# One-hot target matrices of the gathered groups: one tensor-tensor comparison, or eight comparisons with a per-partition scalar

### What does this kernel compute?

```python
loops = jnp.arange(n_nodes, dtype=edge_index.dtype)
src = jnp.concatenate([edge_index[0], loops])
...
def _gcn_conv(x, src, dst, norm, W, b, n_nodes):
    xw = x @ W
    msg = xw[src] * norm[:, None]
    agg = jax.ops.segment_sum(msg, dst, num_segments=n_nodes)
    return agg + b
...
h = jax.nn.relu(_gcn_conv(x, src, dst, norm, W1, b1, n_nodes))
h = jax.nn.relu(_gcn_conv(h, src, dst, norm, W2, b2, n_nodes))
```

### Which lines change?

One VectorE operation that compares a broadcast iota (128 x 8 x 128) with eight broadcast columns of target numbers becomes eight operations, each of which compares the iota (128 x 128) with one column given as a per-partition scalar. The output, its type (bf16) and the waits stay; the semaphore is raised by the eighth.

```diff
@@ -816,8 +816,9 @@
                     kk = (r - 1) * NGATH + k
                     if kk >= 2:
                         eng.wait_ge(applied, gather_end(kk - 2))
-                    nc.vector.tensor_tensor(gathot[kk % 2][:, :, :], iota0[:, :].unsqueeze(1).to_broadcast([P, U, P]),
-                                            slo[:, GFIRST + k, :].unsqueeze(2).to_broadcast([P, U, P]), ALU.is_equal).then_inc(gathot_up, 1)
+                    for u in range(U):
+                        last = nc.vector.tensor_scalar(gathot[kk % 2][:, u, :], iota0[:, :], slo[:, GFIRST + k, u:u + 1], None, ALU.is_equal)
+                    last.then_inc(gathot_up, 1)
```

### What does the profiler show before the change?

One profiled execution on the slowest core, in us unless ns is written; L12 is line 12 of the kernel. 1 busy time (PEld: TensorE's weight loads), 2 busy tenths in 40 slices (PEclk: granted clock), 3 DMA queues, 4 the chain that ended last, 5 costly groups with the idle time before them and its releaser, 6 DMA issues. The chain is left out here.

```text
span 5488.2 us, 70591 instructions
## 1 busy us (share of the span) xinstructions
PE 3634.7 (66%) x25957; PEld 3245.1 (59%) x25957; DVE 1772.6 (32%) x4699; ACT 1192.7 (22%) x1798; POOL 2968.5 (54%) x2933
## 2 busy tenths in 40 slices
PE   4599986787588768875333333333577777778777
PEld 3477765776577667765332333333466677777777
DVE  6377662222422232224221212223522222222223
ACT  2344432000100000000222222223322222222223
POOL 1355553666555555553666666664255555555551
PEclk9899997888688878887665666666677767676676
DMA  2244433565355545553111111111211111111111
GB/s 77 78 150 153 148 136 121 191 203 181 124 190 190 178 144 189 189 179 123 31 33 34 34 35 34 34 34 25 62 34 34 34 34 34 34 34 34 34 33 28
DMA packets 188186, 503.16 MB, mean 92 GB/s; under 512 B 72138, under 2 KB 118474, under 8 KB 163914
## 3 DMA queue, kind: packets, MB, share of 16 engines
q1 hardware_dynamic: 97740, 331.80, 16.6%
q0 software_dynamic: 90112, 166.90, 13.2%
HBM read 397.36 MB, written 101.15 MB: 91 GB/s over the span
## 5 line engine op out<-in xcount | busy, mean ns | idle before, releaser
L631 POOL DMA_INDIRECT work_all<-parts_dram,idx_all x1120 | 1167.4, 1042 | 801.8 <-PE ps L1057 433.3
L1136 PE MATMUL ps<-arena 128*120 128x288 bf16 x9016 | 1323.0, 297 | 129.3 <-issue 80.0
L1136 PEld LDWEIGHTS ps<-arena 128*120 128x120 bf16 x9016 | 1176.5, 139 | 274.2 <-issue 111.2
L1604 POOL DMA_INDIRECT arena<-table,idx_all x832 | 791.4, 951 | 791.4 <-DVE arena L1713 434.1
L1217 POOL DMA_INDIRECT arena<-table,idx_all x832 | 833.6, 1002 | 400.5 <-issue 240.0
L1350 PE MATMUL ps<-arena,w 96*96 96x128 bf16 x832 | 95.8, 282 | 791.1 <-ACT arena L1235 623.8
L1350 PEld LDWEIGHTS ps<-arena,w 96*96 96x96 bf16 x832 | 76.3, 168 | 809.0 <-ACT arena L1235 635.5
L826 DVE TENSOR_REDUCE spare<-ps 120x96 f32<-120x288 f32 (+1 forms) x324 | 147.7, 456 | 1126.9 <-remote 500.5
L473 DVE TENSOR_TENSOR aggX<-aggX,ps 96x128 f32 x208 | 59.0, 284 | 1186.8 <-remote 825.7
L1774 PE MATMUL ps<-M,arena 96*128 96x96 f32 x1664 | 405.5, 342 | 27.5 <-issue 20.9
L1000 PE MATMUL ps<-arena,spare 128*128 128x500 bf16 x1104 | 334.1, 388 | 72.1 <-ACT arena L700 47.1
(11 more groups left out here) (326 smaller groups left out, 4969.1 us busy)
## 6 DMA issues: line engine op xcount, KB each, us to landing
arena<-blocks_dram SPq DMA_DIRECT2D x138, 1500.0 KB
blocks_dram<-arena SPq DMA_DIRECT2D x46, 1500.0 KB
arena<-table,idx_all POOLq DMA_INDIRECT x1664
work_all<-parts_dram,idx_all POOLq DMA_INDIRECT x1120
parts_dram<-arena SPq DMA_DIRECT2D x28, 504.0 KB, 3.1
arena<-qtable SPq DMA_DIRECT2D x104, 72.0 KB
ea_dram<-arena SPq DMA_DIRECT2D x1, 4992.0 KB, 13.8
arena<-ea_dram SPq DMA_DIRECT2D x1, 4992.0 KB
```

The lines of the kernel that those rows point to most:

```text
L631: eng.indirect_dma_start(out=gat_rows[kk % 3][:, u, :], out_offset=None, in_=parts_dram[:, :], in_offset=bass.IndirectOffsetOnAxis(ap=idx_ ...
L1136: last = nc.tensor.matmul(apply_ps[n % 2][0:w, :], blk[m % 3][:, b, 0:w], Hs[:, b, :], start=b == 0, stop=b == NB - 1)
L1604: eng.indirect_dma_start(out=rows[g % NROW][:, u, :], out_offset=None, in_=table[:, :], in_offset=bass.IndirectOffsetOnAxis(ap=idx_all[:, ...
```

### How fast was the old version?

| what | value |
|---|---|
| time, median of 3 | 5486.52 us |
| profiled execution, own time | 5489.89 us |
| profiled execution, span | 5488.2 us |
| TensorE busy | 3634.7 us (66%) |
| VectorE busy | 1772.6 us (32%), 4699 instructions |
| GpSimd busy | 2968.5 us (54%) |
| line 819, VectorE, 140 instructions | 171.5 us, first at 222.2, last at 2511.9 us |
| between 220 and 2520 us: TensorE, VectorE, GpSimd busy | 1823.82, 851.99, 1292.32 us of 2300 |
| between 400 and 760 us (first round): TensorE, VectorE busy | 325.62, 243.76 us of 360 |
| granted TensorE clock, whole span | 0.758 of full speed |

### What was expected?

In the four rounds TensorE's products set the pace, with waits for block loads. 5486.5 us plus 0 to 5 us from the first round, nothing from rounds two to four or GpSimd, gave 5488 us, range 5480 to 5498 us.

### Did it help?

New time over old: 1.0056, so slower.

The kernel became slower: 5519.09 us median of 26 runs (5479.62 to 5547.31), beside 5485.2 us (5461.08 to 5520.0, also 26 runs) for the kernel before. The ratio is 1.0056, with a 95% interval of 1.0039 to 1.0073 (the two medians by themselves are 33.9 us, 0.62%, apart). Single runs of one kernel spread over more than 1%, as much as twice the effect, so only medians of several runs can carry a verdict here, and a single profile can't.

What follows compares the result with a forecast made beforehand.

Steps and rivals of the forecast that it cites:

- The size of the piece: VectorE's one-hots per gathered group, 1.22 us before: about 0.43 us more each, 60 us over the run.
- none of it reaches the path: Rounds two to four: one-hots are made under a block's 49 products (6.17 us), so the longer piece adds nothing.
- block loads: The four rounds, 222 to 2518 us: TensorE's products set the pace, with waits for block loads in between.
- The first round, 0 to 5 us: VectorE, 68% busy, catches up 0.43 us within two or three tiles; 0 to 5 us where it doesn't.
- The strongest way to the other side: First round: operands come late behind every one-hot piece, 35 groups pay 0.43 us each, 15 us, giving 5501 us.
- GpSimd's relief, nothing: GpSimd's issue, sharing time with VectorE: a small relief, falling on an engine that waits anyway.
- Late one-hots: Rounds two to four: the prediction held that the one-hots are needed only a whole unit later.

Runs made afterwards that it cites:

- the short kernel with the spare tile: The kernel after with a 16-bit iota for the eight comparisons, plus an unwritten tile of 32 bytes per partition, no reduction: 5435.42 us, ratio 0.9979 to the kernel before.

### Why was the prediction wrong?

The forecast was 5488 us, between 5480 and 5498, with an 81% chance of no change. The kernel took 5519.09 us against 5485.2 us, 0.56% more by the ratio (1.0056, 1.0039 to 1.0073).

**What set the outcome.** VectorE's piece per gathered group, the one-hots for its eight products, grew from 1.22 to 1.68 us, and in rounds two to four this time isn't hidden. That is the main cause that the runs show; a smaller share of another cause isn't excluded (see the open points). With the change in rounds two to four alone the kernel took 0.67% longer (1.0041 to 1.0093); with the change in the first round alone 0.09% (0.9992 to 1.0026). With the eight operations shortened to 1.39 us by a 16-bit iota there was no loss (ratio 0.9979, 0.9964 to 0.9994), and with a reduction behind them that brought the piece back to 1.67 us (the padded kernel, on another chip) there was one of 0.38% (1.0021 to 1.0054). With the old single operation kept and a reduction behind it, 1.71 us in all, the loss was 0.25% (1.0008 to 1.0042). In us: 0.0067 of 5443 us over 105 groups is 0.35 us per group (0.30 by the medians, 5474.66 and 5443.15), beside the 0.46 us that the piece grew by.

**The size of the piece: right.** From eight similar comparisons that took 1.65 us elsewhere the prediction gave each group 0.43 us more. It was 0.46 us (1.68 against 1.22). Over the run it forecast 60 us of VectorE time; the one-hots took 71.6 us more (243.1 against 171.5), a few pieces of up to 5.27 us among them.

**Rounds two to four, "none of it reaches the path": wrong. This is the step that failed.** The argument was one place in the trace of before: the one-hots end at 1391.25 us, and VectorE then idles for 3.79 us until TensorE has finished the block at 1395. That stretch is one of the undisturbed ones. In much of these rounds VectorE's sums start later than TensorE's rows end: in the kernel before, those of 65 of the 243 units start over 2 us behind the last row of their products. Waits of the kernel before between 900 and 2525 us, longest first in total (us in total, times, longest):

```profile
DVE spare L826 <- remote: 500.5, 45, 28.9
...
DVE spare L826 <- PE ps L1136: 308.0, 62, 42.8
```

and of the kernel after, between 900 and 2560 us:

```profile
DVE spare L827 <- remote: 505.3, 88, 28.5
...
DVE spare L827 <- PE ps L1137: 357.9, 61, 43.4
```

The largest single part of VectorE's idle time ahead of the sums ended "remote", which the profile doesn't explain, and the prediction read idle time as room. The experiments say that it isn't all room: between the short kernel with the spare tile and the padded one, 0.28 us more of VectorE work per group, in an engine that is 33% busy over the kernel, took the ratio from 0.9979 to 1.0038. But the count of these waits isn't the cause either. Over the whole kernel they were 80 and 84 in the two kernels with eight short operations, which lost nothing, and 41 in the kernel with the old tensor-tensor form made longer to 1.71 us, which lost 0.25%. Many of them come with the eight operations, whether time is lost or not.

The prediction also had TensorE wait for block loads in these rounds. In both profiles the blocks had landed at least 4.8 us ahead of their first product.

**The first round, 0 to 5 us: right as far as it could be measured.** The worry was that the operands for building the blocks come late behind each longer piece, up to 15 us. With the change in that round alone the ratio was 1.0009, 5 us, and not clear of zero (0.9992 to 1.0026, which doesn't exclude 14 us). The strongest way to the other side was thus put in the wrong rounds.

**GpSimd's relief, nothing: right.** Its gathers became shorter (mean 1042 to 1019 ns) and it waited longer for TensorE (433.3 to 448.3 us). In the padded kernel they were shorter still, 992 ns, and the kernel was slower than before all the same. The Trainium skill (SBUF — State Buffer, section "Who interferes with whom") says that GpSimd and VectorE share one pair of ports, and that reductions never contend for it; the traces agree: in the kernel with 1.9 us of reductions between the old comparison and its semaphore, 92 gathers ran beside an added reduction and no other VectorE work, and took 946 ns in the mean, as did the 453 that ran beside nothing.

**Late one-hots: seen in the trace, but not the main cause.** After the change eight of 140 groups started within 0.2 us of the end of their one-hots, and none before, so TensorE does wait for them in places. But its weight loads were idle for only 1.2 us in all ahead of these eight groups, of the 34 us that the kernel lost. And in the kernel with the change in rounds two to four alone only one group did, and in the padded short kernel none, and both were slower. In the old tensor-tensor form, 1.9 us of added VectorE work ahead of the semaphore cost 0.20% (1.0001 to 1.0038) and the same work behind it 0.23% (1.0004 to 1.0043): as far as so small losses can tell, it is VectorE's being taken up that costs there, not when the one-hots come.

**What stays open.** Three things. The loss isn't proportional to length: the old form lost 0.25% when its piece was made 1.71 us long, and 0.20% at 3.07 us. The change lost more (1.0056, and 1.0059 when measured again) than the padded kernel of the same length (1.0038) and the old form of that length (1.0025); the intervals against the kernel before overlap (1.0039 to 1.0073 against 1.0021 to 1.0054 and 1.0008 to 1.0042), but timed side by side on one chip the change took 5531.85 us and the padded kernel 5520.97, 0.2% less. So a share of the float32 comparisons themselves is likely, and what it consists in isn't shown: the 16-bit comparisons of the padded kernel hold up GpSimd's gathers less (last section), and the padded kernel was granted a higher clock (0.768 against 0.762). And what holds back TensorE's signals, and by which link 0.3 us of VectorE work lengthens the rounds, the records don't show. TensorE's waits in rounds two to four, before (900 to 2525 us) and after (900 to 2560 us):

```profile
PE ps L1023 <- DVE spare L826: 99.9, 25, 18.5
PE ps L1136 <- issue: 80.0, 102, 2.4
...
PE ps L1137 <- issue: 134.7, 185, 2.4
PE ps L1024 <- DVE spare L827: 65.2, 21, 15.7
```

TensorE was idle 416 us there in place of 388. But what it waited for by name, VectorE's sums, became less, and the waits that the profile can't name ("issue", over all lines) went from 191 to 240 us. Block loads aren't the link, as the blocks had landed at least 4.8 us ahead of their first product in both profiles, and neither are TensorE's waits for gathered rows (43.5 us before, 42.9 after). The granted clock didn't fall either: over the runs of the change measured again it had a mean of 0.762, against 0.759 before, and with the change in rounds two to four alone 0.765 against 0.763.

### What carries over to other kernels?

Before idle time of an engine is called room, look at what ended it over the whole stage: where much of it ended by something that the profile can't name, one quiet stretch of the timeline shows the best case, not the usual one, and the chance of a loss has to be larger. Eight operations with a scalar operand can be longer than one with two tensors (1.68 against 1.22 us); with a 16-bit input they were 1.39 us, and the loss was gone. Where the runs of one kernel spread over 1%, say from several timed runs and not from a pair of profiles where the time went, give an experiment its own control when it needs a new tile, and time the kernels that are to be compared on the same chip.

### What did the runs show of the hardware?

An instruction that waits for TensorE can start well behind the last row of what it waits for. In the kernel after:

```profile
1099.01 6.21 PE L1137 MATMUL ps<-arena 128*120 128x288 bf16 x49
...
1108.69 0.46 DVE L827 TENSOR_REDUCE spare<-ps 120x96 f32<-120x288 f32 x1 [3.30 <-remote]
```

The block's last product ends at 1105.22 us in the rows, and the reduction that waits for it starts at 1108.69. The ends of TensorE's rows can't all be taken as the moments when the work was done and seen. Whether the row is early or the signal late is open.

A gather that GpSimd issues beside VectorE's tensor-tensor comparison takes longer than alone. From the timeline of the kernel before:

```profile
1324.37 1.22 DVE L819 TENSOR_TENSOR gathot<-iota,arena 128x1024 bf16<-128x1024 f32 x1
1325.10 1.30 POOL L631 DMA_INDIRECT work_all<-parts_dram,idx_all  x1 [0.30 <-issue]
1326.71 0.94 POOL L631 DMA_INDIRECT work_all<-parts_dram,idx_all  x1 [0.30 <-issue]
```

1.30 us beside it, 0.94 us behind it. Over the whole trace of before, the 87 gathers that overlapped this comparison and no other VectorE work took 1477 ns in the mean, and the 561 beside nothing 946 ns. Beside the eight float32 scalar comparisons it was 1243 ns (111 gathers, kernel after); beside eight with a 16-bit iota 958 ns (103 gathers), hardly more than the 944 ns beside nothing in that trace. A gather of the kernel after, beside eight float32 comparisons that ran from 1103.72 to 1105.40:

```profile
1103.99 1.38 POOL L631 DMA_INDIRECT work_all<-parts_dram,idx_all  x1 [0.30 <-issue]
```

The Trainium skill (SBUF — State Buffer, section "Who interferes with whom") infers that a tensor-tensor operation doesn't hold up GpSimd's making of descriptors. These rows show a gather held up beside one (1477 ns in the mean against 946), and the measurement decides; they don't tell which port it was.
